# Transposing x into a free score bank, and moving layer norm's steps, in a graph attention kernel

**Profiler page.** The page is one execution under the profiler, slowest core; times in us unless marked ns, Lnnn a source line. Parts: engine busy times, 40 slices in busy tenths (PEclk is TensorE's granted clock), DMA queues, the critical chain, the costliest instruction groups (busy, mean ns, idle before and its releaser), DMA issues.

```text
span 1114.6 us, 51383 instructions
## 1 busy us (share of the span) xinstructions
PE 1059.9 (95%) x22188; PEld 904.6 (81%) x22188; DVE 953.3 (86%) x1727; ACT 872.6 (78%) x1157; POOL 918.7 (82%) x1032
## 2 busy tenths in 40 slices
PE   5799999999999999999999999999999999999997
PEld 3688888878888788887888878888788888888876
DVE  4798888989899888998889988899888988888884
ACT  2687888878787788887888778887787878888884
POOL 2698888888799887998878888788978889788795
PEclk9899999999999999999999999999999999999999
DMA  8640414515135142342424333332334414125101
GB/s 234 191 118 20 118 51 113 144 24 125 39 107 134 41 116 78 88 107 50 106 80 113 79 78 78 106 98 69 86 81 115 103 45 116 51 78 134 38 16 59
DMA packets 70367, 101.10 MB, mean 91 GB/s; under 512 B 10496, under 2 KB 36352, under 8 KB 70144
## 3 DMA queue, kind: packets, MB, share of 16 engines
q1 hardware_dynamic: 70144, 97.82, 33.6%
HBM read 22.28 MB, written 8.39 MB: 28 GB/s over the span
## 4 chain that ended last, share of the span: by engine, by line
PE 89%; DVE 5%; issue 3%; SPq 1%; ACT 1%; DMA 1%; DVEq 0%; ACTq 0%
PE work L464 25%; PE scores L448 21%; PE work L490 20%; PE work L381 10%; PE work L408 5%; PE work L476 4%; PE work L392 3%; DVE ring L649 2%; SPq L231 1%; ACT probs_t L759 1%; DVE minus_mean L578 1%; PE work L364 1%; DVE stats L568 0%; DVE full L612 0%; DVE var_eps L579 0%
## 5 line engine op out<-in xcount | busy, mean ns | idle before, releaser
L649 DVE CUSTOM_DVE_ANT_0 ring<-scores,mask 128x1024 f32<-128x1024 f32 x512 | 605.0, 1218 | 63.8 <-PE scores L448 59.5
L464 PEld LDWEIGHTS work<-ident,ring 64*128 64x128 f32 x8192 | 311.8, 139 | 135.1 <-DVE h_t L605 31.7
L757 ACT COPY probs_t<-work 128x1024 f32<-128x1024 f32 x288 | 291.0, 1010 | 164.4 <-PE work L464 161.5
L464 PE MATMUL work<-ident,ring 64*128 64x64 f32 x8192 | 351.1, 225 | 31.5 <-DVE h_t L605 20.5
L806 POOL TENSOR_SCALAR ring<-ring,rowmin 128x1024 f32<-128x1024 f32 x224 | 252.1, 1125 | 127.2 <-DVE rowmin L649 123.7
L448 PE MATMUL scores<-k,q 64*128 64x512 f32 x2048 | 344.6, 433 | 9.6 <-DMA k<-ring 9.2
L747 ACT ACTIVATE ring<-ring,rowmin 128x1024 f32<-128x1024 f32 x288 | 330.8, 1149 | 14.5 <-DVE rowmin L649 14.5
L814 POOL TENSOR_TENSOR pair_sum<-probs_t 128x512 f32<-128x512 f32 x224 | 291.3, 1300 | 9.6 <-ACT probs_t L759 9.6
L759 ACT ACTIVATE probs_t<-work 128x1024 f32<-128x1024 f32 x224 | 229.5, 1025 | 40.1 <-PE work L464 37.2
L490 PE MATMUL work<-probs_t,v 128*32 128x128 f32 x8192 | 247.0, 273 | 0.0
L490 PEld LDWEIGHTS work<-probs_t,v 128*32 128x32 f32 x8192 | 226.3, 110 | 0.0
(11 more groups left out here) (51 smaller groups left out, 725.9 us busy)
## 6 DMA issues: line engine op xcount, KB each, us to landing
q<-split SPq DMA_DIRECT2D x248, 128.0 KB, 2.7
k<-split SPq DMA_DIRECT2D x240, 128.0 KB, 2.8
xh<-in_x_dram SPq DMA_DIRECT2D x32, 256.0 KB, 4.3
res<-in_x_dram SPq DMA_DIRECT2D x32, 256.0 KB, 3.3
out_dram<-res SPq DMA_DIRECT2D x32, 256.0 KB, 2.6
mask<-in_adj_dram SPq DMA_DIRECT2D x8, 512.0 KB, 6.7
k<-ring SPq DMA_DIRECT2D x16, 128.0 KB, 2.9
q<-ring SPq DMA_DIRECT2D x8, 128.0 KB, 2.8
```

The lines of the kernel that those rows point to most:

```text
L464: mm = pe.transpose(banks[:, r, t * QP:(t + 1) * QP], ring[rows, u % RING, t * P:(t + 1) * P], ident[rows, rows])
L649: dve.tensor_tensor_reduce(ring[:, slot, :], scores[u % 2][:, :], mask[:, half * QT + qt, :], 1.0, 3.4e38, ALU.add, ALU.min, rowmin[:, slo ...
L757: act.copy(dst, work[WORK_OF[j]][:, :, :]).then_inc(block_taken, 1)
```

**Old kernel.**

| what | value |
|---|---|
| time, median of 3 runs (lowest to highest) | 1118.16 us (1117.47 to 1118.35) |
| the profiled execution: its time, its span | 1116.44 us, 1114.6 us |
| TensorE matmuls busy | 1059.9 us, 95% |
| VectorE busy | 953.3 us, 86% |
| ScalarE busy | 872.6 us, 78% |
| GpSimd busy | 918.7 us, 82% |
| granted TensorE clock, mean | 0.995 |
| chain that ended last | TensorE 89%, VectorE 5%, issue 3% |

**Computes.**

```python
h = maximum(layernorm(x), 0)
q, k, v = h @ Wq + bq, h @ Wk + bk, h @ Wv + bv      # split into 8 heads
scores = einsum('bqhd,bkhd->bhqk', q, k) / sqrt(32) + (1 - adj) * -1e9
out = einsum('bhqk,bkhd->bqhd', softmax(scores), v).reshape(b, n, d)
result = x + out @ Wo + bo
```

**Change tried.** The transposes of a quarter of x go to `scores[(u + 5) % 2]`, once the mask of unit u + 5 has read it, and behind the first half of the projection; the next score waits until VectorE has read them out. VectorE does their relus ahead of its wait for the projection. Layer norm's steps on VectorE stand at the end of a group, behind the scaling of the attention output, and in groups that have no q or k to split; two quarters of x are loaded and normalised one batch earlier. `NORM` lists quarter, batches ahead, and the groups of statistics, of aggregation, and of GpSimd's root and normalisation.

```diff
-    NORM = [(1, 2), (3, 4), (5, 6), (6, 7)]
+    NORM = [(2, 1, 1, 5, 7), (3, 1, 6, 7, 8), (0, 2, 12, 13, 15), (1, 2, 14, 15, 19)]
+    NORM_FIRST = [(0, 1, 0, 1, 3), (1, 1, 2, 3, 5), (2, 1, 4, 5, 7), (3, 1, 6, 7, 8), (0, 2, 12, 13, 15), (1, 2, 14, 15, 19)]
...
+    def norm_of(b, n, place):
+        entries = [(e, b) for e in (NORM_FIRST if b == 0 else NORM)]
+        before = [(e, b - 1) for e in (NORM_FIRST if b == 1 else NORM)] if b > 0 else []
+        return [(e[0], c + e[1]) for e, c in before + entries if e[place] == n + GROUPS * (b - c) and c + e[1] < B]
...
                 if not last:
                     for q in range(QUARTERS):
-                        load_x(b + 1, q)
+                        if first or q >= 2:
+                            load_x(b + 1, q)
...
                 spread(b, "q", 3)
+                if b + 2 < B:
+                    for q in range(2):
+                        load_x(b + 2, q)
...
+            def transpose_x(b, arg, banks):
+                wait_for(pe, xn_ready, nth(b, "h", arg))
+                for c in range(G):
+                    for t in range(2):
+                        for r in range(2):
+                            rows = slice(r * QP, (r + 1) * QP)
+                            at = r * QH + (2 * c + t) * QP
+                            mm = pe.transpose(banks[:, at:at + QP], xh[rows, arg, t, c * P:(c + 1) * P], ident[rows, rows])
+                mm.then_inc(product["h"], 1)
...
                     wait_for(pe, block_taken, U * b + u + 1)
                     for what, arg, off in prep_of(n, first, last):
-                        prep_half(b + off, what, arg, work[0], False, None)
+                        if what != "h":
+                            prep_half(b + off, what, arg, work[0], False, None)
+                    for what, arg, off in prep_of(n, first, last):
+                        if what == "h":
+                            wait_for(pe, masked_ready, U * b + u + AHEAD + 1)
+                            transpose_x(b + off, arg, scores[(u + AHEAD) % 2])
 
                     wait_for(pe, block_taken, U * b + u + 2)
                     transposes(b, u + 2)
                     for what, arg, off in prep_of(n, first, last):
-                        prep_half(b + off, what, arg, work[0], True, halves_of(b, n))
+                        if what != "h":
+                            prep_half(b + off, what, arg, work[0], True, halves_of(b, n))
+                    for what, arg, off in prep_of(n, first, last):
+                        if what == "h":
+                            wait_for(pe, h_ready, nth(b + off, what, arg))
                     score_ahead(u + AHEAD + 2)
                     score_ahead(u + AHEAD + 3)
 
                     for what, arg, off in prep_of(n, first, last):
-                        prep_banks_free(b + off, what, arg)
+                        if what != "h":
+                            prep_banks_free(b + off, what, arg)
                     transposes(b, u + 3)
...
+            def h_out(b, arg, banks):
+                wait_for(dve, product["h"], nth(b, "h", arg))
+                for c in range(G):
+                    dst = h_t[:, c, arg * 2 * P:(arg + 1) * 2 * P].rearrange("p (t r i) -> p r t i", t=2, r=2)
+                    src = banks.rearrange("p (r n) -> p r n", r=2)[:, :, c * P:(c + 1) * P]
+                    relu = dve.tensor_scalar(dst, src.rearrange("p r (t i) -> p r t i", t=2), 0.0, None, ALU.max)
+                relu.then_inc(h_ready, 1)
...
                 def norm_at(n):
-                    if not last:
-                        for q, (statistics, aggregate) in enumerate(NORM):
-                            if n == aggregate:
-                                norm_step(b + 1, q, 2)
-                                norm_step(b + 1, q, 3)
-                            if n == statistics:
-                                norm_step(b + 1, q, 0)
-                                norm_step(b + 1, q, 1)
+                    for q, c in norm_of(b, n, 3):
+                        norm_step(c, q, 2)
+                        norm_step(c, q, 3)
+                    for q, c in norm_of(b, n, 2):
+                        norm_step(c, q, 0)
+                        norm_step(c, q, 1)
 
                 for n in range(GROUPS):
                     u = HG * n
                     mask_ahead(u + AHEAD)
                     mask_ahead(u + AHEAD + 1)
-                    norm_at(n)
-
                     for what, arg, off in prep_of(n, first, last):
-                        wait_for(dve, product["qk" if what in "qk" else what], nth(b + off, what, arg))
-                    for what, arg, off in prep_of(n, first, last):
-                        prep_out(b + off, what, arg, work[0])
+                        if what == "h":
+                            h_out(b + off, arg, scores[(u + AHEAD) % 2])
+                        else:
+                            wait_for(dve, product["qk" if what in "qk" else what], nth(b + off, what, arg))
+                            prep_out(b + off, what, arg, work[0])
                     mask_ahead(u + AHEAD + 2)
                     mask_ahead(u + AHEAD + 3)
                     if n > 0 or not first:
                         scale_attention(b - (n == 0), (n - 1) % GROUPS)
                     for what, arg, off in prep_of(n, first, last):
                         low_part(b + off, what, arg)
+                    norm_at(n)
...
-                    for q, (_, aggregate) in enumerate(NORM):
-                        if n == aggregate + 1 and not last:
-                            root(b + 1, q)
-                            normalise_x(pool, b + 1, q)
+                    for q, c in norm_of(b, n, 4):
+                        root(c, q)
+                        normalise_x(pool, c, q)
```

More of the change, by code:

```diff
@@ L352, in prep_half @@
             def prep_half(b, what, arg, pair, second, count):
[L354 to L367, removed]
                 if second:
@@ L430, in prep_banks_free @@
                 else:
-                    wait_for(pe, {"h": h_ready, "v": v_ready, "o": y_ready}[what], nth(b, what, arg))
+                    wait_for(pe, {"v": v_ready, "o": y_ready}[what], nth(b, what, arg))
             def score(b, u):
@@ L597, in first_out @@
                                       bank.rearrange("p (t n) -> p t n", n=P), bias, ALU.add).then_inc(v_ready, 1)
-            def prep_out(b, what, arg, pair):
[L601 to L608, removed]
+            def h_out(b, arg, banks):
[5 more added lines that the diff above has]
+                relu.then_inc(h_ready, 1)
+            def prep_out(b, what, arg, pair):
+                if what in "qk":
                     g = arg // HALVES if what == "q" else arg[0]
```

**Estimate beforehand.** The prediction took TensorE to bound the kernel, 95% busy. From 1118 us it subtracted 15 for the groups with x and 5 for the norm steps, giving 1098 us, range 1089 to 1108.

**Outcome.** Change in run time: -2.6%.

The changed kernel takes 1088.96 us (median of 4, 1088.25 to 1089.88) beside 1117.82 us for the kernel before on the same chip: 28.9 us less, a ratio of 0.9743 (95% interval 0.9726 to 0.976). The prediction of 1098 us had the direction; the time lies 0.04 us under the low end of its range, and the gain is 28.9 us where 20 was forecast.

The account below looks back on a forecast made before the run.

Parts of the forecast that it names:

- TensorE bounds the kernel: Whole kernel: TensorE 95% busy and 89% of the chain that ended last; its own work stays, so busy time is the floor.
- the relus fit into VectorE's idle 1.15 us: Groups transposing x: with transposes in a free score bank, 0.67 us of relus fit VectorE's idle time before the projection.
- 0.55 us for each group with x, 15 us in all: The 28 groups transposing a quarter of x: about 0.55 us saved in each, 15 us together.
- 0.1 for new waits: Each group with x: about 0.1 us lost as transposes await a mask, the score awaits relus, and the second half starts later.
- About 5 us from the norm steps: Norm steps between masks and projection copy: moving them saves about 5 us, including waits for v added by judgement.
- The 3.7 us that were reckoned for the waits for the copy of q and k: The 40 waits for the projection's copy: 18.5 us falls to 14.8 at 0.37 us each.
- the waits for v: Waits for v: a gain added by judgement, bringing the norm-step term to about 5 us.
- a norm step ahead of the copy: Between masks and projection copy: a norm step delays the copy; with minus-mean at 1.16 us the wait was 0.92, not 0.37.
- The plain sum of the two terms: Whole kernel: 15 us from groups with x and 5 us from norm steps, simply added: 1118 - 15 - 5 = 1098 us.
- The way to the other side that the prediction named: In 28 groups late masks make TensorE wait 1.4 us before the score instead of 1.12; 1126 us, chance of slower 0.04.

Follow-up runs that it names:

- x part alone: Changed kernel with norm steps, their loads and GpSimd's part as in the kernel before: 1102.1 us, ratio 0.9868 against the kernel before.
- norm part alone: Kernel before with only layer norm's steps moved to ends of groups and the earlier loads; x transposes and relus unchanged: 1110.83 us, ratio 0.9947.

**Why the prediction was right in its direction and 9 us short.**

The main cause of the measured outcome: in the 28 groups that transpose x (four in each of seven batches), VectorE's relus left the stretch between the projection's product and its copy, because they could run while TensorE was computing the projection's second half. The fourth score transposes of such a group waited 1.12 us for VectorE before and 0.35 us after (in the group looked at), and each of these groups became 0.80 to 1.00 us shorter, 23.8 us in all. Both halves of this are needed. With the score bank kept and only the relus put back behind the wait for the projection, the kernel took 1118.57 us instead of 1088.96. With the relus early but x in the projection's own banks, where TensorE's second half must wait for them, it took 1114.47. Both are slower than the 1110.83 of the kernel with the norm steps moved alone.

- That TensorE bounds the kernel and that its waits are what goes: right. Its matmuls were busy 1059.9 us before and 1057.0 after, in a span 28.3 us shorter.
- That the relus fit into VectorE's idle 1.15 us: right. After the change VectorE still waited 0.36 us for the projection in the same group.
- 0.55 us for each group with x, 15 us in all: too small, and this is the term that was mis-sized; groups 8 to 10 gained 0.82 each. The term was 0.67 us for the relus less 0.1 for new waits. The 0.1 was not paid: the next score waited for the relus in 6 places, 0.9 us in the whole run. And the product came sooner: counted from the start of the group's first transposes (505.87 before, 492.58 after), VectorE's wait for the projection ended at 4.94 us before and 4.83 after, so the copy began 0.78 us sooner (5.61 and 4.83), where the relus alone make 0.67. With the norm steps already moved, the x part is worth 1110.83 - 1088.96 = 21.9 us. What brought the product 0.11 us sooner was not isolated. With x in the score bank and the relus back behind the wait, that wait ended at 4.88 us (512.97 - 508.09), so about half of the 0.11 was there without the new order of the relus.
- About 5 us from the norm steps: close. Moved alone they gave 6.8 us, 3.3 of it in groups 4, 2.7 in groups 6 and 0.8 in groups 7. The 3.7 us that were reckoned for the waits for the copy of q and k came out (18.5 to 14.8); the waits for v fell by 2.6 (9.6 to 7.0), where the prediction had allowed about 1.3 by judgement. But the cause was narrower than "a norm step ahead of the copy": in groups 4 and 7 only the batches in which minus-mean took 0.9 us or more gained anything, and where it took 0.17 to 0.24 us the group was as short as after the move.
- The plain sum of the two terms: this hid a coupling. Apart the parts gave 15.5 and 6.8 us, together 28.9. In group 7 the aggregation and minus-mean stood ahead of the relus. As long as both lay inside the wait for the projection, moving them away saved 0.8 us, about 0.15 in each of the five batches with a long minus-mean. Once the relus were what the next score waits for, leaving them there let TensorE idle 1.33 us before the score in a batch where minus-mean took 1.20 us, and 0.30 us in the one where it took 0.17. So over the seven batches this group lost 1.5 us with the x part alone, gained 0.8 with the norm part alone, and gained 6.5 with both. Had all seven been like the short one, it would have gained 7 x 0.55 = 3.9 us with the x part alone (an estimate from that one batch), and most of the coupling would be gone.
- The way to the other side that the prediction named, masks and relus so late that TensorE waits before the next score instead: a real mechanism, but not in this kernel, where that wait is 0.9 us. It appears in full once the relus stand behind the product: 35.6 us of waiting before the score in 28 places, 1118.57 us, and the whole gain gone.

**What to carry to other kernels.**

When one buffer holds two results for the same reader, its release waits for both, and the reader's wait for the later one delays the earlier one too. Giving the earlier result a buffer that is idle anyway pays only if the reader also takes it before it waits for the later one: here, against the kernel with only its norm steps moved, the bank without the order cost 7.7 us, the order without the bank (and with the wait that this brings TensorE) cost 3.6, and both together gained 0.8 us per group, 21.9 in all. Then look at what now waits for the result that was moved, and clear the work ahead of it on the reader, first of all steps that are short on average and long at times; parts of a change that lie in the same stretch are to be priced together, not added.

**What the hardware showed that was not expected.**

VectorE's minus-mean, on 128 x 2 elements, has a median of 220 ns in the kernel before and a longest time of 1218 ns. Twelve of the 32 took 0.7 us or more, and every one of them started 0.04 to 0.38 us after a GpSimd addition and ended 0.02 to 0.03 us after it. The timeline of the kernel before, group 4, and of the kernel with the x part alone, group 7:

```profile
475.50 1.27 POOL L814 TENSOR_TENSOR pair_sum<-probs_t 128x512 f32<-128x512 f32 x1
...
475.64 1.16 DVE L578 TENSOR_SCALAR minus_mean<-moments 128x2 f32<-128x2 f32 x1
```

```profile
493.65 1.27 POOL L827 TENSOR_TENSOR pair_sum<-probs_t 128x512 f32<-128x512 f32 x1
...
493.75 1.20 DVE L587 TENSOR_SCALAR minus_mean<-moments 128x2 f32<-128x2 f32 x1
```

In both, VectorE's instruction starts 0.10 to 0.14 us after GpSimd's and ends 0.03 us after it (476.80 beside 476.77, 494.95 beside 494.92): it seems to stand until GpSimd is done. The Trainium skill, "SBUF — State Buffer", section "SBUF: two separate sides", has VectorE's two-port forms and GpSimd lock one pair of ports for a whole instruction, the later one blocking fully; these two pairs of rows agree with it, though the trace does not tell which form minus-mean took, and no run here took the addition away to prove it. Not every GpSimd instruction does this. In group 6 of six batches of the kernel before, minus-mean started 0.06 to 0.13 us after GpSimd's normalisation of x and took 0.17 us, while GpSimd worked on (spans on GpSimd are rough):

```profile
492.33 1.11 POOL L212 TENSOR_SCALAR xh<-xh,minus_mean,rstd 128x256 f32<-128x256 f32 x2
...
492.39 0.17 DVE L578 TENSOR_SCALAR minus_mean<-moments 128x2 f32<-128x2 f32 x1
```

What sets the two cases apart stays open. Beside the additions a step of 0.2 us held up its engine for up to 1.2 us, at places where TensorE was waiting behind it: the group 4 shown above took 8.66 us, where the one with a short step took 8.12. After the change the longest is 916 ns, at a group's end, and costs next to nothing there: VectorE still idles 0.49 us before its next copy of a projection.
